# A gated convolution layer on eight cores: x and out in contiguous megabytes, and one addition in four moved to GpSimd for the last image

### Which function is being tuned?

```python
# x: (16, 64, 256, 256) float32; OC = 16; 23 thresholds
def _se_branch(z, w1, b1, w2, b2):
    h = relu(einsum('bcl,oc->bol', z, w1) + b1)
    return sigmoid(einsum('bol,co->bcl', h, w2) + b2)

def _L0_conv_ref(feature_in, w1, b1, w2, b2, wf, bf, wf2, bf2):
    zt = _se_branch(mean(feature_in, axis=2), ...)
    zf = _se_branch(mean(feature_in, axis=3), ...)
    out = zf[:, :, :, None] * zt[:, :, None, :]
    out = einsum('bctf,oc->botf', out, wf) + bf
    dcomp = where(out > THRESHOLDS, out, 0.0)
    out = einsum('bktf,ck->bctf', dcomp, wf2) + bf2
    return out * feature_in

# _gn: each image's 64 channels in 32 groups, (v - mean) / sqrt(var + 1e-5)
x = x + _L0_conv_ref(_gn(x), ...)
```

### What was edited?

The host lays x out as (image, chunk, partition, block, 1024) and takes out back in the same order. A chunk is then one contiguous megabyte in DRAM and each partition's share is one run of 8 KB, where there were two runs of 4 KB, with the partitions 128 KB apart. The chunks, their order, the ring and the number of transfers stay. GpSimd adds the mean to piece 0 of chunks 0 to 13 of image 1; ScalarE keeps the other additions. The stores wait for both counters. This is the diff without the definitions of the new counter and a few lines of the host's code:

```diff
-        x_v = x.rearrange("b c (h k i r) f -> b (c h) k i (r f)", h=HALVES, k=BLOCKS, i=CH)
-        out_v = out.rearrange("b c (h k i r) f -> b (c h) k i (r f)", h=HALVES, k=BLOCKS, i=CH)
+        x_v = x.rearrange("b i p k m -> b p k i m")
+        out_v = out.rearrange("b i p k m -> b p k i m")
...
+        def added_by_pool(b, i, n):
+
+            return b == 1 and i < CH - 2 and n == 0
...
+        def wait_ready(eng, q):
+
+            eng.wait_ge(out_ready, q + 1 - pool_adds(q))
+            if pool_adds(q):
+                eng.wait_ge(pool_ready, pool_adds(q))
...
-                sp.wait_ge(out_ready, piece(b, i + 1, 0))
+                wait_ready(sp, piece(b, i, PIECES - 1))
                 sp.dma_start(out_v[b, :, :, i],
...
+            def add_mean(b, i, n):
+
+                pool.wait_ge(scaled, piece(b, i, n) + 1)
+                xs = ring[:, slot(b, i)].rearrange("p k r f -> p k (r f)")[:, :, cols(n)]
+                nc.gpsimd.tensor_scalar(xs, xs, mean[:, b, 0:1], 1.0, ALU.add, ALU.mult).then_inc(pool_ready, 1)
...
+            for i in range(CH - 2):
+                add_mean(1, i, 0)
...
             def add_mean(b, i, n):
+                if added_by_pool(b, i, n):
+                    return
                 q = piece(b, i, n)
...
+    chunks = np.asarray(x).reshape(BATCHES, C, HALVES, BLOCKS, CH, ROWS, F).transpose(0, 4, 1, 2, 3, 5, 6)
+    chunks = np.ascontiguousarray(chunks).reshape(BATCHES, CH, P, BLOCKS, HALF)
```

More of the change, by code:

```diff
@@ L194, in build @@
         out_ready = sem("out_ready")
-        x_v = x.rearrange("b c (h k i r) f -> b (c h) k i (r f)", h=HALVES, k=BLOCKS, i=CH)
-        out_v = out.rearrange("b c (h k i r) f -> b (c h) k i (r f)", h=HALVES, k=BLOCKS, i=CH)
+        pool_ready = sem("pool_ready")
+        x_v = x.rearrange("b i p k m -> b p k i m")
+        out_v = out.rearrange("b i p k m -> b p k i m")
         def number(b, i):
@@ L234, in pieces_by, with pool_adds @@
             return sum(engine == comparer(p // PIECES // CH, p // PIECES % CH, p % PIECES) for p in range(q + 1))
+        def added_by_pool(b, i, n):
+            return b == 1 and i < CH - 2 and n == 0
+        def pool_adds(q):
+            return sum(added_by_pool(p // PIECES // CH, p // PIECES % CH, p % PIECES) for p in range(q + 1))
+        def wait_ready(eng, q):
+            eng.wait_ge(out_ready, q + 1 - pool_adds(q))
+            if pool_adds(q):
+                eng.wait_ge(pool_ready, pool_adds(q))
         def mask(i):
@@ L293, in store_pieces @@
                         for k in range(BLOCKS):
-                            sp.wait_ge(out_ready, piece(b, i, n) + 1 + k)
+                            sp.wait_ge(out_ready, piece(b, i, n) + 1 - pool_adds(piece(b, i, n)) + k)
                             sp.dma_start(out_v[b, :, k, i, cols(n)],
@@ L298, in store_pieces @@
                         return
-                    sp.wait_ge(out_ready, piece(b, i, n) + 1)
+                    wait_ready(sp, piece(b, i, n))
                     sp.dma_start(out_v[b, :, :, i, cols(n)],
@@ L818 @@
     }
-    maps = [{"x": np.ascontiguousarray(x[c * B:(c + 1) * B]), **shared} for c in range(CORES)]
+    chunks = np.asarray(x).reshape(BATCHES, C, HALVES, BLOCKS, CH, ROWS, F).transpose(0, 4, 1, 2, 3, 5, 6)
+    chunks = np.ascontiguousarray(chunks).reshape(BATCHES, CH, P, BLOCKS, HALF)
+    maps = [{"x": chunks[c * B:(c + 1) * B], **shared} for c in range(CORES)]
     nc = bacc.Bacc("TRN2", target_bir_lowering=False, num_devices=1, dynamic_dma_scratch_size=1024)
     args = [nc.dram_tensor(n, a.shape, mybir.dt.from_np(a.dtype), kind="ExternalInput").ap() for n, a in maps[0].items()]
-    out = nc.dram_tensor("out", (B, C, T, F), F32, kind="ExternalOutput").ap()
+    out = nc.dram_tensor("out", (B, CH, P, BLOCKS, HALF), F32, kind="ExternalOutput").ap()
     build(nc, *args, out)
     result = run_bass_kernel_spmd(nc, maps, core_ids=list(range(CORES)))
-    return np.concatenate([r["out"] for r in result.results], axis=0)
+    whole = np.concatenate([r["out"] for r in result.results], axis=0)
+    whole = whole.reshape(BATCHES, CH, C, HALVES, BLOCKS, ROWS, F).transpose(0, 2, 3, 4, 1, 5, 6)
+    return np.ascontiguousarray(whole).reshape(BATCHES, C, T, F)
```

### What does the profiler show before the change?

The page is one execution under the profiler, slowest core; times in us unless marked ns, Lnnn a source line. Parts: engine busy times, 40 slices in busy tenths (PEclk is TensorE's granted clock), DMA queues, the critical chain, the costliest instruction groups (busy, mean ns, idle before and its releaser), DMA issues.

```text
span 256.1 us, 2287 instructions; the slowest of 8 cores (251.8 to 256.1 us)
## 1 busy us (share of the span) xinstructions
PE 195.9 (76%) x744; PEld 88.0 (34%) x744; DVE 208.1 (81%) x277; ACT 126.8 (50%) x171; POOL 59.9 (23%) x46
## 2 busy tenths in 40 slices
PE   0475855758169698779396967979989999999991
PEld 0243432335134243223132323434434444444440
DVE  6367776769227999999879698968889999999992
ACT  0002000000002268668466667746998888888873
POOL 0000000000100439972777777130210000000000
PEclk9999797988659999999979799999999999999998
DMA  7999999993993498699999998940776677676688
GB/s 154 292 274 316 313 331 315 315 307 110 264 358 161 146 253 320 139 348 228 320 319 298 328 319 308 346 164 0 267 291 276 263 282 284 243 292 274 246 318 312
DMA packets 20040, 68.46 MB, mean 267 GB/s; under 512 B 1883, under 2 KB 2779, under 8 KB 20028
## 3 DMA queue, kind: packets, MB, share of 16 engines
q1 hardware_dynamic: 19234, 68.10, 79.4%
q10 hardware_dynamic: 794, 0.21, 0.4%
HBM read 33.96 MB, written 33.55 MB: 264 GB/s over the span
## 4 chain that ended last, share of the span: by engine, by line
DMA 43%; PE 32%; DVE 13%; POOL 4%; ACT 3%; issue 2%; SPq 1%; POOLq 0%; ACTq 0%; DVEq 0%
DMA ring<-x 35%; PE ps_w L742 24%; DMA out<-ring 7%; DVE ring L595 5%; DVE bn L506 4%; PE ps_s L730 3%; PE ps_f L685 3%; DVE dcomp L579 2%; POOL pair_sum L353 2%; ACT ring L432 1%; POOL pair_sum L356 1%; SPq L275 1%; POOLq L103 0%; ACT zin L399 0%; POOL rstd L361 0%
## 5 line engine op out<-in xcount | busy, mean ns | idle before, releaser
L742 PE MATMUL ps_w<-dcomp,wout 128*128 128x512 f32 x256 | 123.9, 608 | 4.3 <-DVE ring L595 3.6
L506 DVE BATCH_NORM_STATS2 bn<-ring 128x6 f32<-128x512 f32 x128 | 81.3, 690 | 22.5 <-DMA ring<-x 22.4
L595 DVE SCALAR_TENSOR_TENSOR ring<-ring,mean,ps_w 128x1024 f32<-128x1024 f32 x63 | 80.3, 1275 | 5.1 <-PE ps_w L742 5.1
L432 ACT ACTIVATE ring<-ring,mean 128x1024 f32<-128x1024 f32 x63 | 72.1, 1147 | 21.8 <-DVE ring L595 21.8
L742 PEld LDWEIGHTS ps_w<-dcomp,wout 128*128 128x128 f32 x256 | 48.7, 194 | 55.9 <-issue 52.2
L685 PE MATMUL ps_w<-ring,con 128*64 128x256 f32 x256 | 37.2, 448 | 26.0 <-DMA ring<-x 26.0
L415 ACT ACTIVATE dcomp<-ps_s 128x512 f32<-128x512 f32 x64 | 37.2, 584 | 14.2 <-PE ps_s L730 14.2
L579 DVE SCALAR_TENSOR_TENSOR dcomp<-dcomp,con 128x512 f32<-128x512 f32 x49 | 37.6, 771 | 3.4 <-ACT dcomp L415 3.3
L685 PEld LDWEIGHTS ps_w<-ring,con 128*64 128x64 f32 x256 | 20.8, 162 | 41.9 <-DMA ring<-x 21.1
L353 POOL TENSOR_TENSOR pair_sum<-ring 128x1024 f32<-128x1024 f32 x11 | 26.0, 2364 | 28.3 <-DMA ring<-x 28.3
L730 PE MATMUL ps_s<-stacked,sel 97*128 97x512 bf16 x64 | 24.7, 391 | 1.6 <-DMA stacked<-gates 1.6
(11 more groups left out here) (50 smaller groups left out, 56.7 us busy)
## 6 DMA issues: line engine op xcount, KB each, us to landing
ring<-x SPq DMA_DIRECT2D x30, 1024.0 KB, 13.5
out<-ring SPq DMA_DIRECT2D x29, 1024.0 KB, 4.6
out<-ring SPq DMA_DIRECT2D x5, 512.0 KB, 4.1
ring<-x SPq DMA_DIRECT2D x4, 512.0 KB, 10.7
stacked<-zin SPq DMA_DIRECT2D x4, 128.0 KB, 3.1
out<-ring SPq DMA_DIRECT2D x2, 256.0 KB, 3.2
stacked<-gates SPq DMA_DIRECT2D x2, 128.0 KB, 3.1
sel<-selectors SPq DMA_DIRECT2D x1, 194.0 KB
```

The lines of the kernel that those rows point to most:

```text
L432: nc.scalar.activation(xs, xs, ACT.Identity, bias=mean[:, b, 0:1]).then_inc(out_ready, 1)
L506: last = nc.vector.bn_stats(bn[:, row:row + 2].rearrange("p r m -> p (r m)"), ring[:, slot(b, i), k, 2 * j:2 * j + 2].rearrange("p r f -> ...
L595: nc.vector.scalar_tensor_tensor(out=xs, in0=xs, scalar=mean[:, b, 0:1], in1=ps_w[:, n], op0=ALU.subtract, op1=ALU.mult).then_inc(scaled, 1)
L742: last = nc.tensor.matmul(ps_w[:, n, k], wout[:, b, k].rearrange("p c h -> p (c h)"), dcomp[:, q % DEPTH, :], start=True, stop=True)
```

### How long did it take before?

| | us |
|---|---|
| time, median of 3 runs (lowest, highest) | 259.64 (259.25, 261.91) |
| span of the profiled execution, slowest core | 256.1 |
| spans of the 8 cores | 251.8 to 256.1 |
| TensorE busy | 195.9 (76%) |
| VectorE busy | 208.1 (81%) |
| ScalarE busy | 126.8 (50%) |
| GpSimd busy | 59.9 (23%) |

### What was expected?

The prediction took transfers to bound two thirds of the kernel and TensorE the last third. Its terms gave 259.6 - 3.4 (first part) - 1.5 (interleaved part) = 254.7 us, additions counted as 0, range 248.5 to 260.5.

### Did it help?

The kernel now needs 1.6% more time.

| | before | after |
|---|---|---|
| time, us, median (lowest to highest), 5 runs each | 259.64 (259.25 to 261.91) | 264.51 (263.9 to 265.81) |
| span of the profiled execution, slowest core, us | 256.1 | 262.7 |
| spans of the 8 cores, us | 251.8 to 256.1 | 251.6 to 262.7 |
| VectorE busy, us | 208.1 | 214.9 |
| ScalarE busy, us | 126.8 | 112.4 |

The ratio is 1.016, with a 95% interval from 1.0096 to 1.0223: slower by 1.6%.

The account below looks back on a forecast made before the run.

Parts of the forecast that it names:

- The step that failed: First part, up to about 73 us: waits run through loads, so 5% of some 68 us comes off, 3.4 us.
- The faster loads: Loads of x: runs of 8 KB in a contiguous megabyte raise their rate by 5%.
- the interleaved part: Full transfer engines from 110 to 150 us: 5% of 55 us would be 2.7 us, counted as 1.5.
- GpSimd's additions: Last stage: they take about 14 x 1.15 us from ScalarE, which does not bind; counted as 0.
- the first term: First part of the kernel: loads of x faster by 5% over some 68 us, a gain of 3.4 us.
- The slack in the interleaved part: From 110 to 150 us: VectorE has only about 5 us of slack in 40, limiting the gain to 1.5 us.
- What made the loads faster: Loads against stores: a load's packet costs more; DRAM or the shape of the runs may be why.
- The way to the other side: Last stage: GpSimd slows VectorE 5% over 60 us, 3 us; 262.6 us without layout gain; slower by over 1%: 0.09.

### Why the prediction of 254.7 us was wrong, with 264.5 measured

**The main cause.** The small weights land later, and VectorE waits for them in the middle of image 0's statistics. On the slowest core the wait is 18.8 us; before the change there was none. With VectorE's scaling of the weight w1f moved behind those statistics, and nothing else altered, the changed kernel took 0.984 of the time before (0.9752 to 0.9934) in place of 1.016 (1.0096 to 1.0223). The kernel before with that scaling moved alike took 1.001 (0.9974 to 1.0052), and with the new layout alone, all additions on ScalarE, it took 1.009 (1.005 to 1.0137) and waited for the weights on all eight cores.

**The step that failed.** The prediction took 5% of some 68 us off the first part, 3.4 us, as if only the loads of x set its end. It left out the second queue. Some hundreds of small packets of weights share the transfer engines with x, and VectorE's program has an instruction that needs all of them, at 40 us, before it may go on with x. Before the change that instruction found its weights landed (35.7 to 39.1 us on the eight cores), so no row of waits named them. The new layout made the packets of x 8 KB in place of 4 KB, and the last weight packet passed at 54.3 to 56.9 us on seven of the cores. Near the end of the weights one of their packets followed the other by 0.17 us before the change and by 0.32 us after it, about one packet of x each time. With contiguous megabytes in runs of 4 KB the weights were in time again, VectorE scaled w1f at 37 to 40 us, and the kernel took 0.991 (0.9857 to 0.9956). In place of 3.4 us gained, the first part lost 5.2 us with the layout alone.

**Why 19 us of waiting cost only 5.** Most of the wait stands where VectorE would have waited for x: those waits fell from 22.4 us to 8.5 on the slowest cores of the kernel before and after. So on the median core image 0's statistics ended at 73.9 us with the layout alone, against 63.3 before: 10.6 us later, not 19. Half of that fell into a gap that was there before: the squeeze stands behind sums over image 1's first chunk, which still had to be loaded, and image 0's relu came only at 76.2 us. With the layout alone it came 5.2 us later, and the end 4.7 us later.

**The faster loads.** The direction was right and the rate was underestimated: 334 to 342 GB/s from 20 to 50 us with runs of 8 KB, against 302 to 314 on the same chip in the old layout, about 11% on the median core where 5% was assumed. The gain is real, but it shows only without the wait, as 1.6% or about 4 us of 259.6, with an interval from 1.7 to 6.4 us. The prediction's 4.9 us, 3.4 in the first part and 1.5 in the interleaved part, lies in it, in part by luck. Set against the old layout with GpSimd's additions on the same chip, the change with the later scaling reached image 0's relu 3.4 us earlier, the very size of the first term, but with a rate that had risen by twice what was assumed: from 50 to 60 us the new layout moved only 238 GB/s on the median core where the old one moved 308, and why is open. From there on nothing was added: the lead was 2.8 us at image 1's relu and 2.2 us at the end. So the 1.5 us of the interleaved part are not shown.

**The slack in the interleaved part.** The prediction bounded that term by the 5 us in 40 for which VectorE was idle on the slowest core. Six of the eight cores had no idle time there before the change either, so it was no slack of the kernel. Their busy time is not all work: a compare of VectorE takes 0.74 us, but up to 2.9 us where it starts beside one of GpSimd's sums of pairs. What binds the interleaved part is not shown by these runs.

**What made the loads faster.** The prediction left open whether DRAM or the shape of the runs made packets of x dear. It was mostly the place in DRAM: contiguous megabytes in runs of 4 KB moved 330 to 337 GB/s against 302 to 314. On the row pitch the Trainium skill, "DMA: Bandwidth & Descriptors", section "Latency and other measured facts", tells that tiles whose rows lie large powers of two apart are copied slower, and advises to pad the pitch or to lay the tiles out contiguously. Here the pitch was 128 KB, and the trace agrees in direction.

**GpSimd's additions.** The prediction counted them as 0, and no effect is shown: alone they took 0.9998 of the time before (0.9943 to 1.0054). GpSimd made 14 of the last image's 32 additions. The prediction took 2.36 us, a GpSimd pass with two operands, as a bound for one of them; it took 1.552 us. ScalarE's busy time fell from 126.8 to about 112 us and moved nothing, because a piece still comes every 1.94 us from TensorE.

**The way to the other side.** The prediction named GpSimd slowing VectorE in the last stage, with 262.6 us. The time did end on that side, but not by that way: VectorE's scaling of a piece took 1.274 us after and 1.275 before, and its compares beside GpSimd's additions took 0.742 to 0.748 us each. VectorE's busy time on the slowest core did grow, from 208.1 to 214.9 us, by its compares (37.6 to 44.6 us), in the interleaved part and beside GpSimd's sums of pairs. Both kernels have these, and before the change six of the eight cores already had six or seven compares of over 1 us.

### What carries over to other kernels?

An in-order engine whose program waits for a side transfer has a deadline that no row of waits shows while it is met; before a change to the main stream's packets or rate, find when each small transfer lands and when it is first needed. Put an instruction that needs late data as late as its consumer allows: here it moved the ratio from 1.016 to 0.984 by moving one call. When a layout changes both contiguity and run length, try them apart. Read slack on every core, not on the slowest alone.

### What did the runs show of the hardware that was not expected?

Small packets that share an engine with a saturated stream pass at about one for one of the stream: 45 beside 51 of 4 KB, 29 beside 30 of 8 KB, 54 beside 55 of 4 KB, in 10 us. Doubling the stream's packets cut their rate from 43 to 51 in 10 us to 26 to 29, by some 40%, although the stream itself ran faster.

Contiguous megabytes were read about 11% faster than rows 128 KB apart from 20 to 50 us (334 to 342 against 302 to 314 GB/s on one chip), and some 9% faster at equal run length (330 to 337).

A compare of VectorE (128x512, both inputs from the on-chip memory) that starts while GpSimd sums a pair of tiles ends 0.55 us after that sum: 285 of the 287 compares over 1 us did, against 0.74 us for one that is not held. Beside GpSimd's additions of the mean, 448 overlapping compares took 0.742 to 0.748 us each.

After the last store's issue the span goes on for 3.7 to 4.3 us in the three kernels with the old layout, and for 3.8 to 7.7 us in the four with contiguous megabytes. Part of the layout's gain is lost there; the cause was not tried.
